# Top-8 scans over contiguous column segments, a reordered message table, and 30 slots in the first tile of a sparse graph kernel

## The chip, the cores and the metric

The kernel runs on one core of one Trainium2 chip. Its metric is device time in microseconds (us) of one execution; lower is better. A profile of one further execution gives the trace that all rows below are read from. The engines are TensorE (PE, with its weight loads as PEld), VectorE (DVE), ScalarE (ACT), GpSimd (POOL) and SyncE (SP, here only a queue that issues transfers).

## The reference

Four graph layers over N = 2048 nodes with D = 128 features share one adjacency matrix `adj` (2048 x 2048, float32, mostly zero, with node degrees that fall as the node number rises). The first three are dense products; the fourth needs a gelu per edge, and that is what the change is about:

```python
x = _layernorm(x + _L0_gnn_ref(...))   # relu(adj @ (x @ kernel) + bias)
x = _layernorm(x + _L1_gnn_ref(...))   # normalised adjacency @ (x @ weight)
x = _layernorm(x + _L2_gnn_ref(...))   # x @ W_self + (adj @ x / deg) @ W_neigh
# layer 3:
s = node_feats @ msg_w[:, :D].T
d = node_feats @ msg_w[:, D:].T
messages = gelu(s[:, None, :] + d[None, :, :] + msg_b)        # exact gelu
aggregated = einsum('ijd,ij->id', messages, adj)
new_feats = concatenate([node_feats, aggregated]) @ upd_w.T + upd_b
h = gelu(new_feats) + node_feats
out = layernorm(h) * ln_w + ln_b                              # and once more x + ..., layernorm
```

A message counts only where `adj[i, j]` is not zero.

## The kernel before, in words

The rows are taken in T = 16 tiles of 128. Tile 0 is special: its first 64 rows, the densest, are worked densely (one row of `adj` broadcast over all partitions, `dense`), and its last 64 rows are split in two halves each, so that 128 partitions hold 1024 columns apiece (`adjV`, QV = 2). The other 1920 rows are sorted by their number of entries on the chip (keys, ranks, a table `rows_by_rank` in memory, and from it the indices `perm`), and tiles 1 to 15 are taken in that order, by indirect loads of whole rows into `pack_in` (`load_rows`, L432, two buffers).

**Packing.** `pack(t)` on VectorE turns a tile's 128 rows into lists of at most SLOTS[t] entries: a column number (`jslot`) and a weight (`wslot`) per slot. It cuts the row into SEGS[t] segments. Segment g holds every SEGS[t]-th column, so that the scans read with a step of SEGS[t] words. For each segment one MAX8 takes the eight largest weights (L788) and one MAX_INDEX finds where they stand (L791; the profile calls it MATCH_VALUE_LOAD and FIND_INDEX8). Then 8 x SEGS[t] candidates are turned into sortable pairs (L795 to L803) and sorted by column, eight at a time, with MAX8 (L808) and MATCH_REPLACE (L812), which read `pairs` word after word.

**Edges.** For each slot GpSimd gathers, for all 128 rows of the tile, one row of the message table `msg_dst_rows` (L489). This table is d for every node, made on TensorE (`table_terms`), copied by ScalarE to `Dn` (L566) and stored by SP (L330) in four pieces. Slots go in groups of GW = 4 through a ring of RING = 8 buffers. For each group VectorE adds the source term (`add_source`, L936), ScalarE makes diagonal matrices of the weights (L683) and takes the gelu (L666), and TensorE sums the products (`sum_edges`).

**Order of the work.** All engines follow one list of steps, one per group. A step does, if due, one dense row (VectorE L923, ScalarE L660), then the group. At the last group of tile t VectorE calls `next_pack(t)`, that is `pack(t + 4)`. GpSimd's own list for tile t is: gather the node rows (L438), gather the slots of tile t (L489), `load_rows(t + 5)`, and after tiles 7, 11 and 15 scatter finished rows to `out` (L445). `load_rows(t + 5)` waits for `s_pfree`, which counts packs whose scans are over: it needs `pack(t + 3)`. Four steps after tiles 4, 8, 12 and 15 a quarter of the nodes gets its update (matrix product, gelu, two layernorms), which holds VectorE and ScalarE together.

`pack(0)` runs after the first layer and ahead of the ranks (L883 on VectorE, L600 on ScalarE; the ranks wait for both). `pack(1)` and `pack(2)` run between the layernorms of layer 1 and of layer 2, `pack(3)` right after those of layer 2, and `pack(4)` to `pack(15)` among the steps. If a row has more entries than SLOTS[t] or a segment eight or more, a flag makes the whole kernel fall into a dense version of layer 3 (`read_flag`).

## Time and profile before

| | us |
|---|---|
| median of 3 runs | 707.67 (705.6 to 709.1) |
| the profiled execution, its own time | 707.02 |
| its span, first to last instruction | 705.2 |
| VectorE busy | 538.2 (76%) |
| TensorE matmul busy | 414.9 (59%) |
| ScalarE busy | 352.6 (50%) |
| GpSimd busy | 352.5 (50%) |

The first 256 us hold the three dense layers, the sorting of rows and the first packs. The rest is layer 3. "Busy" is summed over the whole span, so that it tells little of a stage; an engine's idle time is read together with what ended it.

### The profile page before, as it was taken

Reading aid. Unit: us, or ns where it says so; the run is one execution under the profiler, and the core shown is the slowest. Engines: PE = TensorE matmul, PEld = TensorE weight load, DVE = VectorE, ACT = ScalarE, POOL = GpSimd, SP = SyncE. Lnnn points to the kernel's source line nnn. Section 1 sums busy time; section 2 is a strip of 40 time slices with the busy share of each in tenths; the row PEclk is TensorE's granted clock in tenths of the full one; section 3 lists DMA queues with packets and bytes.
Section 4 is the critical chain, followed back from the end, with each engine's and each line's share of the span. In section 5 each row is a group of like instructions: output and inputs, shape, how many; then the busy total and the mean of one; then the engine's idle time right before and its main releaser. Section 6 shows DMA issues by size and latency. Waiting matters only on the chain.

```text
span 705.2 us, 6415 instructions
## 1 busy us (share of the span) xinstructions
PE 414.9 (59%) x1566; PEld 232.0 (33%) x1582; DVE 538.2 (76%) x1613; ACT 352.6 (50%) x636; POOL 352.5 (50%) x400
## 2 busy tenths in 40 slices
PE   6999878979995889725544352723326433334440
PEld 2445435445443644412322231312113212222230
DVE  3873518964998495688668989898799999899843
ACT  0007654730230239937955764943658543756660
POOL 4010003255320037777777777777717766777321
PEclk9999998989997979977976957767587667677975
DMA  9996882003311025441382323332313333222100
GB/s 343 411 416 207 292 298 60 0 5 94 93 63 61 20 78 158 110 117 53 51 117 53 115 53 116 116 115 57 108 23 100 113 110 110 67 60 60 38 16 16
DMA packets 30210, 79.22 MB, mean 112 GB/s; under 512 B 8533, under 2 KB 18378, under 8 KB 24282
## 3 DMA queue, kind: packets, MB, share of 16 engines
q0 software_dynamic: 13456, 39.53, 20.8%
q1 hardware_dynamic: 15408, 38.73, 15.1%
q10 hardware_dynamic: 1306, 0.53, 0.3%
q8 instruction: 13, 0.21, 0.1%
q14 instruction: 27, 0.22, 0.1%
HBM read 73.33 MB, written 5.37 MB: 112 GB/s over the span
## 4 chain that ended last, share of the span: by engine, by line
DVE 37%; ACT 15%; POOL 14%; issue 13%; PE 11%; DMA 8%; POOLq 0%; DVEq 0%; SPq 0%; ACTq 0%
POOL adjT_sb L489 10%; PE ps L1012 10%; DVE cpos L791 9%; DVE cand L788 8%; ACT adjT_sb L660 7%; DVE adjT_sb L923 4%; DMA pack_in<-in_adj 4%; ACT adjT_sb L683 4%; DVE hid L883 3%; DVE keys L808 2%; POOL rows_by_rank L451 2%; DVE pairs L812 2%; ACT signs L530 1%; ACT adjT_sb L666 1%; DMA adjT_sb<-msg_dst_rows,jslot 1%
## 5 line engine op out<-in xcount | busy, mean ns | idle before, releaser
L489 POOL DMA_INDIRECT adjT_sb<-msg_dst_rows,jslot x269 | 261.1, 971 | 124.1 <-issue 78.0
L1012 PE MATMUL psB<-parts,sel_bf 128*128 128x512 bf16 x240 | 91.6, 475 | 204.8 <-DVE adjT_sb L923 200.9
L923 DVE SCALAR_TENSOR_TENSOR adjT_sb<-adjT_sb,psB 128x1024 f32<-128x1024 f32 x128 | 151.1, 1218 | 34.7 <-ACT adjT_sb L660 34.4
L660 ACT ACTIVATE adjT_sb<-adjT_sb 128x1024 f32<-128x1024 f32 x128 | 140.5, 1140 | 61.3 <-DVE adjT_sb L923 61.2
L1012 PE MATMUL ps<-adjT_sb,X 128*128 128x512 f32 x256 | 115.6, 608 | 6.7 <-DMA adjT_sb<-in_adjT 6.6
L1012 PEld LDWEIGHTS psB<-parts,sel_bf 128*128 128x128 bf16 x256 | 18.5, 106 | 253.2 <-DVE adjT_sb L923 248.2
L1012 PE MATMUL ps<-adjT_sb 128*128 128x128 f32 (+1 forms) x538 | 85.6, 310 | 25.0 <-ACT adjT_sb L666 24.9
L1012 PEld LDWEIGHTS ps<-adjT_sb 128*128 128x128 f32 x538 | 84.7, 227 | 42.3 <-issue 31.1
L791 DVE FIND_INDEX8 cpos<-cand,pack_in 128x8 uint32<-128x64 f32 (+3 forms) x160 | 76.0, 500 | 0.0
L683 ACT ACTIVATE adjT_sb<-ident,wslot 128x128 f32<-128x128 f32 x233 | 74.3, 389 | 0.0
L788 DVE MAX8 cand<-pack_in 128x8 f32<-128x64 f32 (+3 forms) x160 | 67.3, 496 | 6.5 <-DMA pack_in<-in_adj,perm 6.3
L1012 PEld LDWEIGHTS ps<-adjT_sb,X 128*128 128x128 f32 x256 | 49.2, 196 | 65.1 <-issue 64.6
L666 ACT ACTIVATE adjT_sb<-adjT_sb 128x512 f32<-128x512 f32 (+2 forms) x73 | 42.6, 586 | 45.9 <-DVE adjT_sb L936 45.9
L936 DVE TENSOR_TENSOR adjT_sb<-adjT_sb 128x512 f32<-128x512 f32 (+2 forms) x73 | 46.9, 647 | 17.9 <-DMA adjT_sb<-msg_dst_rows,jslot 16.4
L1012 PE MATMUL ps<-adjT_sb,U 128*128 128x512 f32 x128 | 57.8, 604 | 0.0
L416 POOL TENSOR_TENSOR xs<-xs,parts 128x1024 f32<-128x1024 f32 x4 | 8.5, 2123 | 74.9 <-ACT parts L550 74.9
L530 ACT ACTIVATE signs<-pack_in 128x2048 bf16<-128x2048 f32 (+1 forms) x16 | 29.7, 1856 | 17.1 <-DMA pack_in<-in_adj 16.6
L838 DVE TENSOR_TENSOR parts<-parts,adjT_sb 128x2048 f32<-128x2048 f32 x14 | 32.1, 2292 | 6.0 <-DMA adjT_sb<-in_adjT 6.0
L543 ACT ACTIVATE root<-mv,eps_ln 128x4 f32<-128x4 f32 x20 | 5.8, 292 | 60.2 <-DVE mv L741 60.2
L1012 PEld LDWEIGHTS ps<-adjT_sb,U 128*128 128x128 f32 x128 | 24.2, 195 | 26.6 <-issue 26.6
L432 POOL DMA_INDIRECT pack_in<-in_adj,perm x15 | 14.5, 965 | 36.4 <-DVE cpos L791 29.0
L445 POOL DMA_INDIRECT out<-adjT_sb,perm x15 | 15.3, 1021 | 32.2 <-DVE adjT_sb L750 28.3
(138 smaller groups left out, 502.3 us busy)
## 6 DMA issues: line engine op xcount, KB each, us to landing
adjT_sb<-in_adjT SPq DMA_DIRECT2D x16, 1024.0 KB, 8.1
pack_in<-in_adj SPq DMA_DIRECT2D x15, 1024.0 KB, 4.9
adjT_sb<-msg_dst_rows,jslot POOLq DMA_INDIRECT x269, 2.6
xs<-in_adj POOLq DMA_DIRECT2D x16, 128.0 KB, 3.5
node_rows<-adjT_sb SPq DMA_DIRECT2D x4, 512.0 KB, 3.1
msg_dst_rows<-adjT_sb SPq DMA_DIRECT2D x4, 256.0 KB, 2.3
node_rows<-X SPq DMA_DIRECT2D x4, 256.0 KB, 3.6
X<-in_x SPq DMA_DIRECT2D x1, 768.0 KB, 7.3
```

The costliest lines, as they stand in the source:

```text
L489: pl.indirect_dma_start(edge[:, g % RING, k, :], None, table, by_row(jslot[:, FIRST[g] + k:FIRST[g] + k + 1])).then_inc(s_gath[g % RING], 16)
L530: act.activation(signs[:, 0:w], pack_in[:, t % 2, 0:w], ACT.Sign, accum_out=plus[:, t:t + 1]).then_inc(s_plus, 1)
L660: act.activation(gel[:, h, :], dT[:, h * HW:(h + 1) * HW], ACT.Gelu, bias=sT[:, bass.ds(col, 1)] if not isinstance(col, int) else sT[:, co ...
L666: act.activation(e, e, ACT.Gelu).then_inc(s_edge, 1)
L683: ins = act.activation(diag[:, g % RING, k, 0:w], (ident if t else sel_f)[:, 0:w], ACT.Copy, scale=wslot[:, f + k:f + k + 1])
L788: ins = nc.vector.max(cand[:, 8 * g:8 * g + 8], src[:, g::nseg])
L791: ins = nc.vector.max_index(cpos[:, 8 * g:8 * g + 8], cand[:, 8 * g:8 * g + 8], src[:, g::nseg])
L838: ins = nc.vector.tensor_tensor(acc_rows, adjT_sb[:, 0, :] if J == 1 else acc_rows, adjT_sb[:, J, :], ALU.add)
L883: link(nc.vector.tensor_scalar(rank_junk[:, 0:KW[0]], psB[0][:, 0:KW[0]], keycol[:, k:k + 1], 0.0, ALU.is_gt, ALU.add, accum_out=above[:, ...
L923: nc.vector.scalar_tensor_tensor(out=junk[:, h, :], in0=gel[:, h, :], scalar=1.0, in1=psB[h][:, :], op0=ALU.mult, op1=ALU.mult, accum_out= ...
L936: nc.vector.tensor_tensor(e, e, (sxu[:, q % XR, 0:D] if t else SV).unsqueeze(1).to_broadcast([P, n, D]), ALU.add).then_inc(s_pair, 1)
L1012: return nc.tensor.matmul(out_, l, r, start=start, stop=stop)
```

## The change

The columns of `adj` are permuted on the way in (`adjS`), and the packs and the sorting pass read this copy. A segment is now a run of neighbouring words. The permutation spreads neighbouring nodes over the segments: place r*512 + b*32 + a*4 + c holds node c*512 + (16a + b)*4 + r. The message table is stored in the order of the places, so that the place found by a pack is the row number to gather. For this TensorE takes every fourth column of `XT` as weights, and SP stores each piece of the table with four transfers. SEGS is half as large for tiles 0, 1 and 4, twice as large for tile 6, and as before for the others; SLOTS[0] is 30 and no longer 36.

```diff
-SLOTS = [36, 42, 25, 21, 18, 16, 15, 14, 13, 12, 12, 11, 10, 9, 8, 7]
-SEGS = [16, 32, 16, 16, 16] + [8] * 5 + [4] * 6
-MAXC = 8 * max(SEGS)
+SLOTS = [30, 42, 25, 21, 18, 16, 15, 14, 13, 12, 12, 11, 10, 9, 8, 7]
+SEGS = [8, 16, 16, 16, 8, 8, 16, 8, 8, 8] + [4] * 6
+MAXS = max(SEGS)
+SB = 16
+SEGW = N // MAXS
+MAXC = 8 * MAXS
...
-                sp.dma_start(pack_in[:, t % 2, :], adj[t * P:(t + 1) * P, :]).then_inc(s_nat[t % 2], 16)
+                sp.dma_start(pack_in[:, t % 2, :], adjS[t * P:(t + 1) * P, :]).then_inc(s_nat[t % 2], 16)
...
+            spots = table.rearrange("(r b a c) d -> r c a b d", r=TC, b=SB, c=NC)
             for c in range(NC):
                 sp.wait_ge(s_Dnc, c + 1)
-                sp.dma_start(tiles(table)[:, c * TC:(c + 1) * TC, :], Dn[:, c * TC:(c + 1) * TC, :]).then_inc(s_tab, 16)
+                for r in range(TC):
+                    sp.dma_start(spots[r, c], Dn[:, c * TC + r, :]).then_inc(s_tab, 16)
...
-                pl.indirect_dma_start(pack_in[:, t % 2, :], None, adj, by_row(perm[:, t - 1:t])).then_inc(s_pin[t % 2], 16)
+                pl.indirect_dma_start(pack_in[:, t % 2, :], None, adjS, by_row(perm[:, t - 1:t])).then_inc(s_pin[t % 2], 16)
...
-            pl.wait_ge(s_tab, 16 * NC)
+            pl.wait_ge(s_tab, 16 * T)
...
+                L = (N if t else N // QV) // nseg
+                by_seg = lambda v: v.rearrange("p (s k) -> p s k", k=8)
+                first = by_seg(seg_f[:, :])[:, 0:nseg * (L // SEGW):L // SEGW, :]
...
-                    ins = nc.vector.max(cand[:, 8 * g:8 * g + 8], src[:, g::nseg])
+                    ins = nc.vector.max(cand[:, 8 * g:8 * g + 8], src[:, g * L:(g + 1) * L])
...
-                    ins = nc.vector.max_index(cpos[:, 8 * g:8 * g + 8], cand[:, 8 * g:8 * g + 8], src[:, g::nseg])
+                    ins = nc.vector.max_index(cpos[:, 8 * g:8 * g + 8], cand[:, 8 * g:8 * g + 8], src[:, g * L:(g + 1) * L])
...
-                link(nc.vector.scalar_tensor_tensor(out=col, in0=p, scalar=float(nseg * 2 ** JSHIFT), in1=seg_f[:, 0:C],
+                link(nc.vector.scalar_tensor_tensor(out=by_seg(col), in0=by_seg(p), scalar=float(2 ** JSHIFT), in1=first,
                                                     op0=ALU.mult, op1=ALU.add))
...
-                    t = c * TC + i
-                    ins = mm(ps[2][:, i * D:(i + 1) * D], XT[:, t * P:(t + 1) * P], wts[:, MDST, :])
+                    ins = mm(ps[2][:, i * D:(i + 1) * D], XT[:, c * CW + i:(c + 1) * CW:TC], wts[:, MDST, :])
...
+    spot = np.arange(N)
+    r, b, a1, c = spot // CW, spot // (N // TC // SB) % SB, spot // NC % (P // SB), spot % NC
+    adjS = a["adj"][:, c * CW + (a1 * SB + b) * TC + r]
```

Three places show how the lists of instructions change. The first is VectorE's list from `perm` on, which is `pack(1)`, before:

```order
L894 TENSOR_SCALAR perm<-ids 128x15
L788 MAX cand<-pack_in 128x8 x32
L791 MAX_INDEX cpos<-cand,pack_in 128x8 x32
L795 SCALAR_TENSOR_TENSOR cwork<-cpos,seg_f 128x256
L797 TENSOR_SCALAR cjunk,found<-cand 128x256
L798 TENSOR_SCALAR keys,over<-cand 128x32
L799 SCALAR_TENSOR_TENSOR jbits<-cand,cwork 128x256
```

and the same place in the changed kernel, where line numbers are those of its own file:

```order
L902 TENSOR_SCALAR perm<-ids 128x15
L796 MAX cand<-pack_in 128x8 x16
L799 MAX_INDEX cpos<-cand,pack_in 128x8 x16
L803 SCALAR_TENSOR_TENSOR cwork<-cpos,seg_f 128x128
L805 TENSOR_SCALAR cjunk,found<-cand 128x128
L806 TENSOR_SCALAR keys,over<-cand 128x16
L807 SCALAR_TENSOR_TENSOR jbits<-cand,cwork 128x128
```

Sixteen scans of each kind are gone, and everything on the candidates is half as wide.

The second is SP's queue around the table store (L330 before, L335 in the changed kernel), before:

```order
L325 DMA ids<-rows_by_rank 128x15x16
L330 DMA msg_dst_rows<-adjT_sb 128x4x128 x4
L333 DMA node_rows<-X 128x4x128
L337 DMA adjT_sb<-adjT_sb 64x128 x2
L338 DMA node_rows<-adjT_sb 128x4x256
```

and now:

```order
L328 DMA ids<-rows_by_rank 128x15x16
L335 DMA msg_dst_rows<-adjT_sb 8x16x128 x16
L338 DMA node_rows<-X 128x4x128
L342 DMA adjT_sb<-adjT_sb 64x128 x2
L343 DMA node_rows<-adjT_sb 128x4x256
```

Sixteen transfers stand where four stood, each a quarter as large and with a destination in three dimensions; the stores of the node rows come behind them as before.

The third is GpSimd's queue at the first gathers, before:

```order
L432 DMA pack_in<-in_adj,perm 128x2048 x2
L489 DMA adjT_sb<-msg_dst_rows,jslot 128x128 x36
L432 DMA pack_in<-in_adj,perm 128x2048
L438 DMA adjT_sb<-node_rows,perm 128x384
L489 DMA adjT_sb<-msg_dst_rows,jslot 128x128 x42
```

and now:

```order
L437 DMA pack_in<-in_adjS,perm 128x2048 x2
L494 DMA adjT_sb<-msg_dst_rows,jslot 128x128 x30
L437 DMA pack_in<-in_adjS,perm 128x2048
L443 DMA adjT_sb<-node_rows,perm 128x384
L494 DMA adjT_sb<-msg_dst_rows,jslot 128x128 x42
```

Six gathers of the first tile are gone, and with them one step; the rest of GpSimd's queue is as it was.

## Rows read from the trace of the kernel before

**Rows 1.** The chain that ended last: shares of the span by line

```profile
POOL adjT_sb L489 10%; PE ps L1012 10%; DVE cpos L791 9%; DVE cand L788 8%; ACT adjT_sb L660 7%; DVE adjT_sb L923 4%; DMA pack_in<-in_adj 4%; ACT adjT_sb L683 4%; DVE hid L883 3%; DVE keys L808 2%; POOL rows_by_rank L451 2%; DVE pairs L812 2%; ACT signs L530 1%; ACT adjT_sb L666 1%; DMA adjT_sb<-msg_dst_rows,jslot 1%
```

**Rows 2.** VectorE's groups by form: count, busy us, mean ns, idle before

```profile
L791 DVE FIND_INDEX8 cpos<-cand,pack_in 128x8 uint32<-128x512 f32 x24 | 24.7, 1048 | 0.0
L788 DVE MAX8 cand<-pack_in 128x8 f32<-128x512 f32 x24 | 24.3, 1080 | 0.0
L791 DVE FIND_INDEX8 cpos<-cand,pack_in 128x8 uint32<-128x256 f32 x40 | 23.5, 608 | 0.0
L788 DVE MAX8 cand<-pack_in 128x8 f32<-128x256 f32 x40 | 21.3, 603 | 0.0
...
L791 DVE FIND_INDEX8 cpos<-cand,pack_in 128x8 uint32<-128x128 f32 x48 | 16.4, 365 | 0.0
L788 DVE MAX8 cand<-pack_in 128x8 f32<-128x128 f32 x48 | 13.5, 363 | 0.1
...
L808 DVE MAX8 keys<-pairs 128x8 f32<-128x128 f32 x30 | 7.3, 286 | 0.5
...
L812 DVE MATCH_REPLACE8 pairs<-keys,pairs 128x128 f32<-128x128 f32 x22 | 5.9, 276 | 0.0
L808 DVE MAX8 keys<-pairs 128x8 f32<-128x256 f32 x12 | 4.5, 418 | 0.2
...
L812 DVE MATCH_REPLACE8 pairs<-keys,pairs 128x256 f32<-128x256 f32 x10 | 4.0, 409 | 0.0
```

**Rows 3.** The chain in order of time, the scans of pack(1): start, us, what

```profile
176.24 5.55 DVE cand L788 x32
181.81 7.73 DVE cpos L791 x33
```

**Rows 4.** Timeline, ScalarE and VectorE where the ranks end: start, us, what

```profile
144.49 0.29 ACT L600 ACTIVATION_READ_ACCUMULATOR signs<-psB,keycol 128x1 f32 x1
...
145.29 0.08 DVE L883 DVE_READ_ACCUMULATOR hid<-psB,keycol 128x1 f32 x1
```

**Rows 5.** Timeline of TensorE in layer 2, 206 to 234 us

```profile
206.41 7.03 PE L1012 MATMUL ps<-adjT_sb,X 128*128 128x512 f32 x16
...
223.84 1.11 PE L1086 MATMUL ps<-ident,X 128*128 128x128 f32 x4 [8.62 <-DVE X L750]
...
224.75 8.88 PE L1012 MATMUL ps<-adjT_sb,X 128*128 128x512 f32 x16
```

**Rows 6.** Transfers: issues, size each, median us from issue to landing

```profile
msg_dst_rows<-adjT_sb SPq DMA_DIRECT2D x4, 256.0 KB, 2.3
...
out<-adjT_sb SPq DMA_DIRECT2D x1, 64.0 KB, 1.5
```

**Rows 7.** Timeline of GpSimd: first gather, longest wait among the steps, last gather

```profile
256.18 0.95 POOL L489 DMA_INDIRECT adjT_sb<-msg_dst_rows,jslot  x1 [42.38 <-DMA msg_dst_rows<-adjT_sb]
...
525.79 0.95 POOL L432 DMA_INDIRECT pack_in<-in_adj,perm  x1 [14.82 <-DVE cpos L791]
...
660.16 0.95 POOL L489 DMA_INDIRECT adjT_sb<-msg_dst_rows,jslot  x1 [0.30 <-issue]
```

**Rows 8.** Waits of GpSimd for the scans: us in total, times, longest

```profile
POOL pack_in L432 <- DVE cpos L791: 29.0, 4, 14.8
```

**Rows 9.** Timeline of GpSimd: last gathers of tiles 2, 6 and 11

```profile
390.78 0.95 POOL L489 DMA_INDIRECT adjT_sb<-msg_dst_rows,jslot  x1 [0.30 <-issue]
...
489.40 0.95 POOL L489 DMA_INDIRECT adjT_sb<-msg_dst_rows,jslot  x1 [0.31 <-issue]
...
606.42 0.95 POOL L489 DMA_INDIRECT adjT_sb<-msg_dst_rows,jslot  x1 [0.30 <-issue]
```

**Rows 10.** The chain in order of time: scans that follow tiles 2, 6, 11

```profile
397.93 4.18 DVE cand L788 x8
...
517.35 3.95 DVE cand L788 x4
...
629.74 3.93 DVE cand L788 x4
```

More of the change, by code:

```diff
@@ L81, with build @@
 SCATTER_AFTER = [7, 11, T - 1, T - 1]
-def build(nc, x, adj, adjV, adjT, w0, b0, w1, w_self, w_neigh, msg_src, msg_dst, msg_b,
+def build(nc, x, adj, adjS, adjV, adjT, w0, b0, w1, w_self, w_neigh, msg_src, msg_dst, msg_b,
           upd_x, upd_agg, upd_b, ln_w, ln_b, out):
@@ L365, in _ @@
                 pl.memset(m[:, :], v).then_inc(s_pchain, 1)
-            pl.iota(seg_i, pattern=[[1, max(SEGS)], [0, 8]], base=JBASE, channel_multiplier=0).then_inc(s_pchain, 1)
+            pl.iota(seg_i, pattern=[[SEGW, MAXS], [0, 8]], base=JBASE, channel_multiplier=0).then_inc(s_pchain, 1)
             pl.iota(ids[:, :, :], pattern=[[P, NS], [0, 16]], base=P, channel_multiplier=1).then_inc(s_const, 1)
@@ L401, in _ @@
                 pl.wait_ge(s_pchain, n)
-                pl.memset(quarter[q * GV:(q + 1) * GV, :], float(q)).then_inc(s_pchain, 1)
+                pl.memset(quarter[q * GV:(q + 1) * GV, :], float(q * (N // QV))).then_inc(s_pchain, 1)
                 n += 1
@@ L830, in pack @@
                     link(nc.vector.tensor_scalar(cwork[:, 0:K], jtop[:, 0:K], float(JBASE), 0.0, ALU.subtract, ALU.max))
-                    ins = nc.vector.tensor_scalar(j, cwork[:, 0:K], float(QV), quarter[:, :], ALU.mult, ALU.add)
+                    ins = nc.vector.tensor_scalar(j, cwork[:, 0:K], 1.0, quarter[:, :], ALU.mult, ALU.add)
                 ins.then_inc(s_packed, 1)
@@ L1284 @@
     row = lambda v: v.reshape(1, -1)
+    spot = np.arange(N)
+    r, b, a1, c = spot // CW, spot // (N // TC // SB) % SB, spot // NC % (P // SB), spot % NC
+    adjS = a["adj"][:, c * CW + (a1 * SB + b) * TC + r]
     arrays = {
-        "x": a["x"], "adj": a["adj"], "adjT": a["adj"].T,
-        "adjV": a["adj"][P - GV:P].reshape(GV, N // QV, QV).transpose(2, 0, 1).reshape(P, N // QV),
+        "x": a["x"], "adj": a["adj"], "adjS": adjS, "adjT": a["adj"].T,
+        "adjV": adjS[P - GV:P].reshape(GV, QV, N // QV).transpose(1, 0, 2).reshape(P, N // QV),
         "w0": a["L0_gnn_kernel"], "b0": row(a["L0_gnn_bias"]), "w1": a["L1_gnn_weight"],
```

## The prediction

> **What bounds the kernel now.** I read the chain that ended last first, then VectorE's groups by form, then the timelines of GpSimd, VectorE and TensorE around each wait. The chain's shares by line [rows 1] put GpSimd's gathers (L489) first with 10%, but the scans of the packs (L791 and L788) hold 9% and 8%: some 120 us of a 705.2 us span. The scans of 128 and more elements are busy for 123.7 us in all [rows 2], so nearly every scan is on the path. The forms [rows 2] then show what a scan costs, and the timelines of GpSimd [rows 7 to 9] show what is second: from its first gather at 256.18 us to its last at 660.16 us it has 303 transfers to issue, and it waits there only for three of the scans' ends.
>
> **The scans.** MAX8 reads 256 elements of `pack_in` in 603 ns with a step of 8 words, and 256 elements of `pairs`, word after word, in 418 ns [rows 2]. At 128 elements (step 16) it is 363 against 286 ns. From 128 to 256 elements the contiguous form grows by 132 ns, 1.03 ns per element, the stepped one by 240 ns, 1.9 ns per element. FIND_INDEX8 has no contiguous form in this trace. Its nearest rows are MATCH_REPLACE8, which also compares a stream with eight values: 276 and 409 ns, against 365 and 608 ns. I take these for it; the other bound is that it gains nothing. For 512 elements I extend both contiguous lines by 256 elements: 682 and 675 ns, against 1080 and 1048.
>
> That gives each pack's scans: 4 x 512 elements save 4 x (0.398 + 0.373) = 3.1 us (six packs, 10 to 15); 8 x 256 save 8 x (0.185 + 0.199) = 3.1 (packs 5, 7, 8, 9); 16 x 128 save 2.7 (packs 2, 3). Where SEGS changes I count the pitch, since scans overlap by some 80 ns: pack(1) takes 5.55 + 7.73 = 13.3 us [rows 3] and will take 16 x (0.206 + 0.27) = 7.6, so 5.7 less, and its six sorting rounds and small operations on half as many candidates some 2.9 less, by the same slope. pack(0) saves 2.9 and some 2 more in sorting (four rounds instead of five), pack(4) 4.2 + 1. pack(6) goes from 8 x 256 to 16 x 128 with twice the candidates: 1.4 less and 0.8 more.
>
> A rule of the Trainium skill speaks against a part of this. "SBUF — State Buffer", section "Door 1: The DMA port swizzle", says that accesses in one 16-byte line run at full rate and that float32 may step by 4 words for free. By it packs 10 to 15, which step by exactly 4, would gain nothing. The row at 512 elements speaks otherwise: 477 ns above the one at 256, 1.86 ns per element, as at a step of 8. I follow the row, and keep the rule as a rival.
>
> **Stage one, to the first gather at 256.18 us.** The saving of pack(0) is hidden: the ranks that follow need ScalarE's half too, which ends at 144.8 us, while VectorE ends at 145.4 [rows 4]. So 0.6 us of it counts. pack(1) and pack(2) together save 5.7 + 2.9 + 2.7 = 11.3 us. The layernorms of layer 2 behind them come that much earlier, and TensorE, which waited 8.62 us for the first of them until 223.84 us [rows 5], will not wait at all: its work ends at 215.2 us, or 214.6 with the 0.6. So 9.2 us of 11.9 count. The surplus buys something else: 16 matmul records took 7.03 us after a busy stretch and 8.88 us after that wait [rows 5]. Without the wait I take the short one, with the transposes ahead of them 2.2 us. Together 11.4 us. pack(3) lies beside the table store and counts nothing here.
>
> What this stage pays: the table store. Its last piece landed 2.3 us after its issue; a 64 KB transfer lands in 1.5 us [rows 6]. Four of these cost between 1.5 (side by side, 0.8 less) and 6.0 us (one after another, 3.7 more); issues follow each other closely on SP's queue, so I take 1 us more. By "DMA: Bandwidth & Descriptors", section "Why a DMA increments its semaphore by 16 and not by 1", the engines of a transfer are the largest number up to 16 that divides the slowest dimension of both sides, here 8 for the new 8 x 16 x 128 destination. By that rule the part of the transfer above its fixed cost would double and the sum be about 1 us worse. The strided weights of `table_terms` have no row. The last chunk's eight records of 128 columns are an eighth of the 8.88 us in [rows 5], 1.1 us; between nothing and a doubling I take 0.5. Stage one therefore gives 11.4 - 1.5, rounded to 10 us.
>
> **Stage two, first to last gather.** GpSimd's queue holds 303 transfers (269 gathers, 11 row loads, 15 node rows, 8 scatters) in 404.9 us, and waits for scans in it. The list of waits has four with 29.0 us [rows 8]: one of 9.8 us lies ahead of this stage, the others are 14.8 [rows 7], 2.0 and 2.4. Without the usual 0.3 us before each issue that is 18.3 us. That leaves 1.276 us per transfer. Six gathers fewer: 297 x 1.276 = 378.9, 26.0 us less if it never waits. Does it? What counts is how late VectorE is: after tile 2 it starts the next scans at 397.93, 6.2 us after the last gather of the tile ended at 391.7; after tile 6 it is 27.0 us late, after tile 11 22.4 [rows 9, 10]. Packs 6 to 9 save 0.6 + 3 x 3.1 = 9.9, but in the light tile 5 VectorE would then wait for gathers, so I count 8.7 less by tile 6: 18.3 us. The wait of 14.82 us at `load_rows(12)` shrinks by that 8.7 and by pack(10)'s own 3.1, to 3.0. The two other waits, 2.0 and 2.4 us, vanish. So 26.0 - 3.0 = 23.0 us.
>
> **The tail.** After the last gather the kernel needs 44.1 us (661.1 to 705.2), a good part of it because VectorE is still late. With GpSimd's stalls shorter by 15.3 and VectorE faster by 8.7 + 5 x 3.1 until tile 11, the lateness of 22.4 becomes about 14, and pack(15) takes 3.1 more off: 11.5 us less. The floor is the landing of a gather plus a step, some 5 us, so I count 10.5. The rest, the update of the last tiles and the scatters, stays.
>
> **Sum**: 705.2 - 10 - 23.0 - 10.5 = 661.7 us of span. The profiled execution's own time is 1.8 us above its span, which gives 663.5, and the median of the runs shown is 0.65 us above that execution: **664 us**, 6% faster.
>
> What costs nothing: the sorting pass before the ranks reads `adjS` with the same transfers of the same size; the stores of the node rows come 1 us later, and GpSimd needs them after 31 transfers, 39.6 us after its first gather, where it was 37 before. The trace shows no wait for them, so the cover lost is at most 7.7 us plus that 1 us; if it were all needed, GpSimd would wait as long, and the steps behind it.
>
> **The rivals.**
> *FIND_INDEX8 gains nothing from contiguity, MAX8 does* (14%). For it: no row shows the contiguous form. Against it: both kinds show the same excess with a step. Stage one still gives 10 (pack(1) and (2) save 8.6, and 9.2 with the 0.6 is what TensorE can use). In stage two VectorE saves half: lateness after tile 6 of 22, a wait of 8.3 us, 17.7 us of gain; in the tail 4.5. 705.2 - 32.2 + 1.8 + 0.65 = 675.5 us.
> *Steps of 4 words are free* (6%), which is how the 16-byte line of the Trainium skill's page "SBUF — State Buffer" would act here. For it nothing in the trace; against it the slope from 256 to 512 elements. Packs 10 to 15 save nothing: the waits are 14.8 - 8.7 = 6.1 and the old 2.0 and 2.4, so stage two gives 26.0 - 9.9 = 16.1 and the tail nothing. 681.5 us.
> *The step has nothing to do with it* (7%): the difference in rows 2 would be one of `pack_in` against `pairs`. Then only counts change: pack(1) saves 3.2 + 2.9, stage one gives 6, the six gathers 7.5, and pack(6) costs 1.9 more. About 696 us. It is the case in which the change doesn't do what it says; against it, tile and form differ in nothing else that a row shows.
> *Slower* (2%): a half row of tile 0 with a 31st entry, or a segment with an eighth, sets the flag. Then all 2048 rows run densely, 2048 elements each on VectorE, by the 1.03 ns per element of [rows 2] at least 2.1 us a row, so 4.3 ms more. Counted in the input, the fullest half row has 30 entries and the fullest segment 7, so the flag stays down for this draw; it decides from one entry more.
>
> **How the numbers follow.** The forecast, with its bounds, holds 68%: 654 us at best (stage one 12.4, no wait at all, tail 13) to 671. The four rivals hold 29%, and 3% are for what I don't see, which I count as no change or slower. The range goes from 654 over the FIND_INDEX8 case to 682, where 68, 14 and 6 less some misses lie within. Changes under 0.5% (3.5 us) can't be told from none here. Faster: 95%, same 2%, slower 3%.
>
> **What the profile after would show.** MAX8 from `pack_in` at 128, 256 and 512 elements near 286, 418 and 682 ns, and FIND_INDEX8 near 276, 409 and 675. TensorE's transposes (L1086) near 214.6 us without a wait for VectorE. The first gather near 246 us, the last near 627. GpSimd's waits for scans in stage two near 3 us. A tail of some 34 us after the last gather. The forecast is wrong if the scans don't shorten by form, if ScalarE or TensorE ends the waits among the steps so that VectorE's savings are only idle time there, or if the first gather comes much later than 246 because of the sixteen stores.

## The result and the profile after

| | before | after |
|---|---|---|
| median | 708.38 us (705.6 to 709.48, 4 runs) | 668.62 us (667.66 to 670.57, 4 runs) |
| ratio, 95% interval | | 0.9434 [0.9399, 0.947] |
| profiled execution: own time, span | 707.02, 705.2 | 670.57, 668.7 |
| VectorE busy | 538.2 | 480.0 |

The kernel is 5.7% faster, 4.6 us above the 664 forecast. In the chain that ended last (shares of the span by engine and by line) the two kinds of scan, 17% together before [rows 1], are 9% now. GpSimd's gathers (L494), the first line before too, have grown from 10% to 14%:

```profile
POOL 21%; DVE 21%; ACT 19%; PE 16%; issue 15%; DMA 7%; SPq 0%; POOLq 0%; DVEq 0%; ACTq 0%
POOL adjT_sb L494 14%; PE ps L1020 12%; ACT adjT_sb L665 6%; DVE cpos L799 5%; DVE adjT_sb L931 4%; DVE cand L796 4%; ACT adjT_sb L688 4%; DMA pack_in<-in_adjS 4%; PE psB L1020 3%; POOL rows_by_rank L456 2%; DMA xs<-in_adj 2%; ACT signs L605 2%; ACT signs L535 2%; ACT adjT_sb L671 1%; POOL xs L423 1%
```

VectorE's groups by form (count, busy us, mean ns) answer to [rows 2]. Every scan of `pack_in` now costs what the contiguous neighbours cost before:

```profile
L799 DVE FIND_INDEX8 cpos<-cand,pack_in 128x8 uint32<-128x128 f32 x72 | 18.9, 283 | 0.0
L799 DVE FIND_INDEX8 cpos<-cand,pack_in 128x8 uint32<-128x512 f32 x24 | 16.0, 685 | 0.0
L799 DVE FIND_INDEX8 cpos<-cand,pack_in 128x8 uint32<-128x256 f32 x40 | 15.9, 419 | 0.0
L796 DVE MAX8 cand<-pack_in 128x8 f32<-128x512 f32 x24 | 14.8, 679 | 0.0
L796 DVE MAX8 cand<-pack_in 128x8 f32<-128x128 f32 x72 | 14.4, 276 | 6.2 <-DMA pack_in<-in_adjS,perm 6.2
L796 DVE MAX8 cand<-pack_in 128x8 f32<-128x256 f32 x40 | 13.5, 411 | 0.0
```

GpSimd's timeline, first gather, longest wait for scans, last gather, answers to [rows 7]:

```profile
252.95 0.96 POOL L494 DMA_INDIRECT adjT_sb<-msg_dst_rows,jslot  x1 [47.19 <-DMA msg_dst_rows<-adjT_sb]
...
502.95 0.94 POOL L437 DMA_INDIRECT pack_in<-in_adjS,perm  x1 [0.85 <-DVE cpos L799]
...
633.62 0.95 POOL L494 DMA_INDIRECT adjT_sb<-msg_dst_rows,jslot  x1 [0.31 <-issue]
```

The wait of 14.82 us is down to 0.85, and it is the only one for scans left. The last gather comes 26.5 us earlier, but the first one only 3.2 us. TensorE's timeline in layer 2 answers to [rows 5]; its last line is the first piece of `table_terms`:

```profile
216.45 0.60 PE L1094 MATMUL ps<-ident,X 128*128 128x128 f32 x4
216.89 7.03 PE L1020 MATMUL ps<-adjT_sb,X 128*128 128x512 f32 x16
...
229.41 1.90 PE L1020 MATMUL ps<-wts,adjT_sb 128*128 128x128 f32 x8
```

The transposes start 7.4 us earlier and without the wait of 8.62 us, and the sixteen records behind them take 7.03 us instead of 8.88. The first piece of `table_terms`, at 239.12 us before, starts at 229.41. So by 229 us a gain of 9.7 us was there; of it 6.5 us were spent between there and 252.95.

### The profile page after: what moved, and what is told of

The parts are those of the page before. It is cut to its first block, busy times and chain, and to the rows that moved or that the text cites. A ratio compares the mean times of both kernels' runs of the same rounds, so it can differ in the third digit from the quotient of the medians.

```text
span 668.7 us, 6309 instructions
## 1 busy us (share of the span) xinstructions
PE 425.3 (64%) x1555; PEld 241.1 (36%) x1570; DVE 480.0 (72%) x1534; ACT 352.2 (53%) x629; POOL 348.3 (52%) x394
## 3 DMA queue, kind: packets, MB, share of 16 engines
q0 software_dynamic: 13264, 39.14, 20.5%
## 4 chain that ended last, share of the span: by engine, by line
POOL 21%; DVE 21%; ACT 19%; PE 16%; issue 15%; DMA 7%; SPq 0%; POOLq 0%; DVEq 0%; ACTq 0%
POOL adjT_sb L494 14%; PE ps L1020 12%; ACT adjT_sb L665 6%; DVE cpos L799 5%; DVE adjT_sb L931 4%; DVE cand L796 4%; ACT adjT_sb L688 4%; DMA pack_in<-in_adjS 4%; PE psB L1020 3%; POOL rows_by_rank L456 2%; DMA xs<-in_adj 2%; ACT signs L605 2%; ACT signs L535 2%; ACT adjT_sb L671 1%; POOL xs L423 1%
## 5 line engine op out<-in xcount | busy, mean ns | idle before, releaser
L494 POOL DMA_INDIRECT adjT_sb<-msg_dst_rows,jslot x263 | 256.9, 977 | 127.0 <-issue 78.6
L1020 PE MATMUL ps<-adjT_sb 128*128 128x128 f32 (+1 forms) x526 | 88.9, 323 | 30.5 <-ACT adjT_sb L671 30.5
L1020 PEld LDWEIGHTS ps<-adjT_sb 128*128 128x128 f32 x526 | 88.0, 239 | 47.1 <-issue 34.0
L1020 PEld LDWEIGHTS psB<-parts,sel_bf 128*128 128x128 bf16 x256 | 17.5, 104 | 214.2 <-DVE adjT_sb L931 210.4
L944 DVE TENSOR_TENSOR adjT_sb<-adjT_sb 128x512 f32<-128x512 f32 (+3 forms) x72 | 46.1, 643 | 33.4 <-DMA adjT_sb<-msg_dst_rows,jslot 29.5
L799 DVE FIND_INDEX8 cpos<-cand,pack_in 128x8 uint32<-128x128 f32 (+2 forms) x136 | 50.8, 394 | 0.0
L671 ACT ACTIVATE adjT_sb<-adjT_sb 128x512 f32<-128x512 f32 (+3 forms) x72 | 41.7, 580 | 13.8 <-DVE adjT_sb L944 13.8
L796 DVE MAX8 cand<-pack_in 128x8 f32<-128x128 f32 (+2 forms) x136 | 42.7, 387 | 6.2 <-DMA pack_in<-in_adjS,perm 6.2
L419 POOL DMA_DIRECT2D xs<-in_adj x16 | 8.3, 527 | 43.9 <-DMA adjT_sb<-in_adjT 40.6
```

The lines of the kernel that those rows point to most:

```text
L494: pl.indirect_dma_start(edge[:, g % RING, k, :], None, table, by_row(jslot[:, FIRST[g] + k:FIRST[g] + k + 1])).then_inc(s_gath[g % RING], 16)
L671: act.activation(e, e, ACT.Gelu).then_inc(s_edge, 1)
L796: ins = nc.vector.max(cand[:, 8 * g:8 * g + 8], src[:, g * L:(g + 1) * L])
L799: ins = nc.vector.max_index(cpos[:, 8 * g:8 * g + 8], cand[:, 8 * g:8 * g + 8], src[:, g * L:(g + 1) * L])
L944: nc.vector.tensor_tensor(e, e, (sxu[:, q % XR, 0:D] if t else SV).unsqueeze(1).to_broadcast([P, n, D]), ALU.add).then_inc(s_pair, 1)
L1020: return nc.tensor.matmul(out_, l, r, start=start, stop=stop)
```

## The experiments

Executions differ early on: the load of rows by rank (GpSimd's first transfer into `pack_in`) starts between 167.8 and 174.7 us in the profiles below, ahead of nearly all that the change touches. So I cut each profile into three parts: A from that load to the first gather, B from the first to the start of the last gather, C from there to the end of the span. The column "to last copy" is a piece of A, from that load to ScalarE's table load, which follows the copy of the message table's last piece; "to gather" is the rest of A, the last piece's way to memory. Medians and ratios are from timed runs.

| run | median us | ratio to before, 95% | A | to last copy | to gather | B | C |
|---|---|---|---|---|---|---|---|
| before | 708.38 | | 86.0 | 83.4 | 2.6 | 404.0 | 45.0 |
| changed | 668.62 | 0.9434 [0.9399, 0.947] | 81.1 | 76.7 | 4.4 | 380.7 | 35.1 |
| r1_again | 669.24 | 0.9425 [0.9399, 0.9452] | 79.4 | 75.2 | 4.3 | 380.8 | 35.1 |
| r2_weights | 666.17 | 0.9374 [0.9341, 0.9406] | 75.8 | 71.4 | 4.4 | 381.1 | 35.6 |
| r3_store | 667.85 | 0.9411 [0.9381, 0.9441] | 79.3 | 76.7 | 2.6 | 380.9 | 35.7 |
| r4_both | 663.85 | 0.9355 [0.9319, 0.9391] | 74.7 | 72.1 | 2.6 | 380.2 | 36.1 |
| r5_slots36 | 675.16 | 0.9532 [0.9456, 0.9609] | 80.8 | 76.4 | 4.3 | 386.0 | 33.7 |
| r6_step_all | 707.93 | 1.0002 [0.996, 1.0045] | 87.3 | 83.0 | 4.3 | 402.8 | 44.4 |
| r7_step_late | 686.97 | 0.9702 [0.9627, 0.9777] | 79.2 | 74.8 | 4.4 | 388.5 | 45.3 |
| r8_half | 662.75 | 0.9346 [0.9263, 0.9429] | 80.7 | 76.4 | 4.3 | 377.3 | 32.4 |
| r9_again | 669.5 | 0.9453 [0.9399, 0.9507] | 79.5 | 75.1 | 4.3 | 379.4 | 35.2 |
| r10_split | 665.07 | 0.9397 [0.9361, 0.9434] | 75.6 | 71.4 | 4.2 | 380.8 | 35.7 |
| r11_sp8 | 670.24 | 0.9478 [0.9437, 0.9519] | 80.6 | 71.0 | 9.6 | 379.5 | 35.6 |
| r12_layout | 684.08 | 0.9668 [0.963, 0.9706] | 87.1 | 82.8 | 4.3 | 385.4 | 34.0 |

A program's A, B and C repeat within 1.6 us (changed, r1_again, r9_again). r1 to r4, r5 to r8 and r9 to r12 ran on three occasions, where before had medians of 710.5, 707.71 and 708.93, so differences of medians across them are uncertain by some 3 us; those of B and C are firmer. My theory was that the forecast's steps hold and that stage one is short because two of its prices were too low, the strided weights and the sixteen stores. The rivals: the early clock alone, or something else in the stage.

**r1_again.** The changed kernel once more, without an edit, beside the next three.

> The changed kernel once more, as the reference for the others of this job and as a second profile. In the first profile the steps up to the ranks, which the change doesn't touch, ended 1.7 us later than before (first row load by rank at 171.88 us against 170.21) beside a stretch from 60 to 70 us with a granted TensorE clock of 0.62 against 1.00. Theory A (that was this execution, not the change): the time is again near 668 us, and a second profile has that row load near 170 us in at least some executions. Rival B (the change or its extra input delays the loads): it stands at 172 again.

669.24 us, A 79.4. The row load by rank starts at 168.74 us here, so the 1.7 us by which it was late in the changed kernel's profile need not come from the change. A is 1.6 us shorter too, and the products on TensorE between the first and the second piece of the table show where. In the changed kernel

```profile
233.42 0.63 PE L1020 MATMUL psB<-wts,YT 128*128 128x128 f32 x2
```

and in r1_again

```profile
230.18 0.39 PE L1020 MATMUL psB<-wts,YT 128*128 128x128 f32 x2
```

Seven such pairs in a row took 0.63 us each there and 0.39 us here.

**r2_weights.** `table_terms` reads its weights word after word.

```diff
-                    ins = mm(ps[2][:, i * D:(i + 1) * D], XT[:, c * CW + i:(c + 1) * CW:TC], wts[:, MDST, :])
+                    ins = mm(ps[2][:, i * D:(i + 1) * D], XT[:, (c * TC + i) * P:(c * TC + i + 1) * P], wts[:, MDST, :])
```

> The changed kernel with the table terms' weights read word after word again, so that the rows of the message table belong to other nodes than the packs ask for (values differ, work and sizes don't). Theory A (the strided weight loads cost what the trace shows: 1.90 us instead of 1.05 for the eight records of the first chunk, and about 1 us in each of the next two, all of it on the path to the first gather): 2 to 4 us faster than the changed kernel, first gather 2 to 4 us earlier. Rival B (as in the prediction, 0.5 us for the last chunk alone): at most 1 us.

The table's rows then stand under the wrong nodes. A is 75.8, 3.7 us less than in r1_again, all of it ahead of the last copy; the median is 3.1 us lower. TensorE's timeline of r2_weights, the first three of the four pieces:

```profile
231.56 1.05 PE L1020 MATMUL ps<-wts,adjT_sb 128*128 128x128 f32 x8
...
236.30 1.06 PE L1020 MATMUL ps<-wts,adjT_sb 128*128 128x128 f32 x8
...
238.14 1.13 PE L1020 MATMUL ps<-wts,adjT_sb 128*128 128x128 f32 x8 [0.78 <-ACT adjT_sb L571]
```

and the two pieces that follow the first one of the changed kernel:

```profile
236.64 2.03 PE L1020 MATMUL ps<-wts,adjT_sb 128*128 128x128 f32 x8
...
239.44 2.21 PE L1020 MATMUL ps<-wts,adjT_sb 128*128 128x128 f32 x8 [0.78 <-ACT adjT_sb L571]
```

Eight products with weights taken at every fourth column need 1.90 to 2.21 us in the first three pieces, with neighbouring columns 1.05 to 1.13. From the first piece to ScalarE's table load it is 14.0 us here (231.56 to 245.57), 19.2 in the changed kernel (229.41 to 248.57), 17.5 in r1_again and 17.4 in r9_again (232.43 to 249.85), which is the changed kernel on the occasion of r10_split. With neighbouring columns it was 14.5 in before and in r4_both: there the last four transposes took 1.11 us, and 0.66 here. So the stride itself costs some 3 us, and up to 0.5 more goes with the transposes' clock. The changed kernel's 1.6 us on top are the slower products shown above. Its windows (us, busy time and count of each engine, granted clock in the third last column, 1.00 for 2.4 GHz and 0.50 for 1.2) have a mean clock between the two levels, where r9_again had 1.00 in both:

```profile
230.00:236.00 6.00, 4.64 (x23) 4.45 (x23) 1.29 (x5) 1.27 (x3) 0.00 (x0) 0.75 0.16 44
236.00:242.00 6.00, 4.87 (x21) 4.42 (x19) 3.07 (x13) 1.51 (x3) 0.00 (x0) 0.78 0.10 25
```

Of the nine profiles with strided weights four show these slower products (changed, r3_store, r5_slots36, r8_half), of the five with neighbouring columns none. Whether the stride brings the clock down is not shown.

**r3_store.** Four stores of the old form in place of sixteen.

```diff
-                for r in range(TC):
-                    sp.dma_start(spots[r, c], Dn[:, c * TC + r, :]).then_inc(s_tab, 16)
+                sp.dma_start(tiles(table)[:, c * TC:(c + 1) * TC, :], Dn[:, c * TC:(c + 1) * TC, :]).then_inc(s_tab, 16)
...
-            pl.wait_ge(s_tab, 16 * T)
+            pl.wait_ge(s_tab, 16 * NC)
```

> The changed kernel with the message table stored by four transfers in the old order (the gathers then fetch rows of other nodes; work and sizes are the same). Theory A (the last four stores cost 4.4 us from the last copy to the first gather, against 2.6 before): 1.8 us faster, first gather 1.8 us earlier. Rival B (the prediction's 1 us): 1 us.

The way from the last copy to the gather is 2.6 us as before, against 4.4: the stores cost 1.8 us. The median (1.4 us below r1_again's, with overlapping runs) and A (79.3 against 79.4) can't show it, as this profile has the slower products ahead of the last copy and r1_again has not. The groups of issues (ns shortest/median/longest, first to last start) say why; in the changed kernel

```profile
L335 SPq DMA_DIRECT2D msg_dst_rows<-adjT_sb x16: 570/570/739, 232.0 to 250.4; - x16
```

and in r3_store

```profile
L334 SPq DMA_DIRECT2D msg_dst_rows<-adjT_sb x4: 359/360/371, 232.4 to 248.9; - x4
```

Three issues stand ahead of the last one, at some 0.6 us each: 1.8 us. The last 64 KB piece itself takes as long to its reader as 256 KB did before: 2.55 us from issue to gather (250.4 to 252.95), against 2.6.

**r4_both.** Both edits together.

> Both of the above together: the table as before the change, all else as after. Theory A (the two costs add, and nothing else holds the first gather back): 4 to 6 us faster than the changed kernel, so about 663 us, and the first gather 4 to 6 us earlier, near 247 to 249 us or, with the 1.7 us of the early steps taken off, 246. Rival B (the lower clock from 232 us on comes from something else, such as TensorE's idle time there, and stays): 3 us or less.

663.85 us and A 74.7. The forecast's gain of this stage ahead of its two prices was 11.4 us. Of it 0.6 lies ahead of the row load, and so outside A: 86.0 - 10.8 is 75.2. With both edits A is 4.7 us shorter than in r1_again, 3.0 ahead of the last copy and 1.7 behind it, so the two edits account for what stage one lacks there. The changed kernel's own profile lacks 1.6 us more, the slower products.

**r5_slots36.** Only the slots of tile 0 go back.

```diff
-SLOTS = [30, 42, 25, 21, 18, 16, 15, 14, 13, 12, 12, 11, 10, 9, 8, 7]
+SLOTS = [36, 42, 25, 21, 18, 16, 15, 14, 13, 12, 12, 11, 10, 9, 8, 7]
```

> The changed kernel with SLOTS[0] back at 36. Theory A (GpSimd's queue bounds the steps from first to last gather, 381.6 us for 297 transfers in the profile after): six gathers more at 1.276 us, so 7.7 us slower than the changed kernel, near 677 us, all of it between first and last gather; the fifth sorting round of pack(0) stays hidden. Rival B (VectorE and ScalarE bound the steps): under 4 us.

5.9 us slower than r1_again's median, which ran on another occasion; by the two ratios it is 7.6. B grows by 5.3 and C shrinks by 1.4, which fits a VectorE with more time to catch up. The parts give 3.9 us, less than the six gathers' 7.7, and the medians don't decide between the two.

**r6_step_all.** Packs 1 to 15 scan with a step again, from `adj` in its own order, and the flag is kept down; all else stays as in the changed kernel. The column numbers found are then wrong.

```diff
+FIRST_STEP = 1
...
-                pl.indirect_dma_start(pack_in[:, t % 2, :], None, adjS, by_row(perm[:, t - 1:t])).then_inc(s_pin[t % 2], 16)
+                pl.indirect_dma_start(pack_in[:, t % 2, :], None, adj if t >= FIRST_STEP else adjS, by_row(perm[:, t - 1:t])).then_inc(s_pin[t % 2], 16)
...
+                SEG = lambda g: src[:, g::nseg] if t >= FIRST_STEP else src[:, g * L:(g + 1) * L]
...
-                    ins = nc.vector.max(cand[:, 8 * g:8 * g + 8], src[:, g * L:(g + 1) * L])
+                    ins = nc.vector.max(cand[:, 8 * g:8 * g + 8], SEG(g))
...
-                    ins = nc.vector.max_index(cpos[:, 8 * g:8 * g + 8], cand[:, 8 * g:8 * g + 8], src[:, g * L:(g + 1) * L])
+                    ins = nc.vector.max_index(cpos[:, 8 * g:8 * g + 8], cand[:, 8 * g:8 * g + 8], SEG(g))
...
```

> The changed kernel with the packs 1 to 15 scanning with a step of as many words as there are segments, over rows of adj in its own order; counts of scans, slots and gathers stay, and the flag is held at zero. Columns found are then wrong. Theory A (a step of more than one word costs VectorE as in the trace of before: 603 against 411 ns at 256 elements): the scans take 363, 603 and 1080 ns again and the time is some 30 us longer than the changed kernel's, near 699 us (the prediction gave 696 for this case). Rival B (pack_in is slower than pairs for another reason than the step): no change in the scans, 669 us.

707.93 us, no difference from before (1.0002 [0.996, 1.0045]), more than I expected: 39 us go with the step. GpSimd's waits are back; in this kernel

```profile
POOL pack_in L438 <- DVE cpos L801: 31.7, 5, 15.1
```

against one of 0.85 us in the changed kernel (one of the five, 6.35 us, lies ahead of B). Without contiguous scans the six gathers fewer bring B only 1.2 us, from 404.0 to 402.8: what is not gathered is waited for. The smaller SEGS bring 3.5 us by the first piece of the table, and the weights and the stores take 4.8 behind it, so A is 87.3 against 86.0.

**r7_step_late.** The same edit for tiles 10 to 15 alone (FIRST_STEP = 10), without the hold on the flag. They step by exactly 4 words.

> The changed kernel with a step of 4 words (16 bytes) in the scans of packs 10 to 15 alone; the columns found are then wrong in these tiles. Theory A (a step of 4 words costs as any other, and VectorE has little slack beside GpSimd): scans of 512 elements take 1080 and 1048 ns instead of 679 and 685, 18.6 us more of VectorE's time, and the kernel is 13 to 18 us slower, 681 to 686 us. Rival B (steps within 16 bytes are free): no change. Rival C (the scans slow down but lie in VectorE's slack beside GpSimd): slower by less than 6 us.

686.97 us, 1 us beyond the range I gave, and 17.7 above r1_again's median: 7.8 us of it in B and 10.2 in C. VectorE's forms at 512 elements:

```profile
L801 DVE FIND_INDEX8 cpos<-cand,pack_in 128x8 uint32<-128x512 f32 x24 | 24.7, 1048 | 0.0
L798 DVE MAX8 cand<-pack_in 128x8 f32<-128x512 f32 x24 | 24.2, 1067 | 0.0
```

and at 256, contiguous in the same run, 418 and 411 ns. The tile is `pack_in` in both: the rival by which tile and not step decides is out, and so is the one by which steps of 4 are free.

**r8_half.** The scans of tiles 4 to 15 (both kinds) read half a segment each, so that entries in the other half are left out, and the flag is kept down.

```diff
-                    ins = nc.vector.max(cand[:, 8 * g:8 * g + 8], src[:, g * L:(g + 1) * L])
+                    ins = nc.vector.max(cand[:, 8 * g:8 * g + 8], src[:, g * L:g * L + (L // 2 if t >= FIRST_LATE else L)])
...
```

> The changed kernel with packs 4 to 15 scanning only the first half of each segment (entries in the other half are left out; slots and gathers stay as many, and the flag is held at zero): some 2.1 us less of VectorE's time in each of 12 packs, 25 us in all. Theory A (after the change GpSimd's queue is the bound among the steps, and VectorE's further savings only shorten how late it is at the end): first to last gather stays within 1 us of 381 us, the tail of 34 us loses 0 to 5, so 664 to 669 us. Rival B (VectorE and ScalarE still set the pace): 10 us or more faster, below 659 us.

VectorE is spared half the elements of twelve packs, and the kernel gains 6.5 us over r1_again, 3.5 of it in B and 2.7 in C. That is 1 us below the 664 to 669 I gave, and B moved by more than the 1 us I allowed, though by far less than the rival wanted. VectorE's waits (us in total, times, longest) say whom it waits for instead; in r8_half

```profile
DVE adjT_sb L944 <- DMA adjT_sb<-msg_dst_rows,jslot: 50.0, 24, 6.0
```

and in the changed kernel

```profile
DVE adjT_sb L944 <- DMA adjT_sb<-msg_dst_rows,jslot: 29.5, 16, 3.8
```

Most of what VectorE is given (some 25 us by my expectation) it spends waiting for gathers, 20.5 us more than in the changed kernel. After the change GpSimd's queue sets B but for some 3 us.

**r9_again, r10_split, r11_sp8.** r2 to r4 change the table and so leave out a part of what it must hold. This version keeps all of it. A tile of weights in natural order holds node c*512 + i*128 + 64h + 4b + r in partition 64h + 4b + r, so each half tile goes to places in a 16 x 4 pattern, in a store of 32 KB.

```diff
-                    ins = mm(ps[2][:, i * D:(i + 1) * D], XT[:, c * CW + i:(c + 1) * CW:TC], wts[:, MDST, :])
+                    ins = mm(ps[2][:, i * D:(i + 1) * D], XT[:, (c * TC + i) * P:(c * TC + i + 1) * P], wts[:, MDST, :])
...
+            spots = table.rearrange("(r b i h c) d -> h i c b r d", r=TC, b=SB, i=TC, h=2)[0]
...
+                    sp.dma_start(spots[r, c], Dn[0:P // 2, c * TC + r, :]).then_inc(s_tab, 16)
...
+            halves = table.rearrange("(r b i h c) d -> h i c b r d", r=TC, b=SB, i=TC, h=2)[1]
+            for c in range(NC):
+                pl.wait_ge(s_Dnc, c + 1)
+                for i in range(TC):
+                    pl.dma_start(halves[i, c], Dn[P // 2:P, c * TC + i, :]).then_inc(s_tabp, 16)
...
```

The diff is that of r10_split, which has the first half tiles on SP's queue and the second ones on GpSimd's; r11_sp8 has all on SP's, two after another; r9_again is the changed kernel on the same chip.

> The changed kernel once more, as the measure for the other three runs on this chip. Both theories: 666 to 671 us, first gather 79 to 82 us after the row load by rank.

> Full computation in the same table order. table_terms takes its weights word after word again, each stored tile then holds 2 x 64 rows whose places lie in a 16 x 4 pattern, and eight stores of 32 KB bring in a piece: four from SP's queue, four from GpSimd's, which waits there anyway. If the strided weights are the miss of stage one (my theory), they give back 4 to 5 us as they did alone (first gather 76 to 77 us after the row load instead of 79 to 81), and four stores per queue cost what four cost now: 664 to 666 us. Rival: stage one is late for another reason (the copies or the stores set it), and smaller, more numerous stores through GpSimd's queue cost what the weights give: no difference from the changed kernel, 667 to 671 us.

> The same with all eight stores of a piece on SP's queue. If the issue time on the queue counts (360 to 570 ns each), the last piece needs four issues more, 1.4 to 2.3 us after the split version: 666 to 668 us. If only the landing counts, it equals the split version.

r10_split runs at 665.07 us (663.99 to 666.34), r9_again at 669.5 (666.87 to 673.17): 4.4 us less, no overlap, and the fastest kernel here that does the whole computation. Its A is 75.6, near r2_weights' 75.8. Splitting the last piece's eight issues over two queues costs what four cost on one: 4.2 us from copy to gather. GpSimd's timeline in r10_split:

```profile
241.60 2.02 POOL L487 DMA_DIRECT2D msg_dst_rows<-adjT_sb  x4 [3.53 <-ACT adjT_sb L578]
245.57 1.01 POOL L501 DMA_INDIRECT adjT_sb<-msg_dst_rows,jslot  x1 [1.95 <-DMA msg_dst_rows<-adjT_sb]
```

r11_sp8 loses all of it again, 5.2 us above r10_split where I expected 1.4 to 2.3. SP's timeline (start, us, count) shows what I left out:

```profile
227.92 20.38 SPq L336 DMA_DIRECT2D msg_dst_rows<-adjT_sb  x32
248.34 0.58 SPq L339 DMA_DIRECT2D node_rows<-X  x1
```

32 issues in 20.4 us are 0.64 us each, so a piece takes 5.1 us to issue. The copies of the second, third and fourth piece end at about 233, 235 and 240 us. The queue is still busy with the third when the fourth is ready. Backlog and four more issues make the 5.3 us by which the way to the gather grows (9.6 against 4.2).

**r12_layout.** The changed kernel with SEGS and SLOTS of before in all tiles but tile 6, scans contiguous.

```diff
-SLOTS = [30, 42, 25, 21, 18, 16, 15, 14, 13, 12, 12, 11, 10, 9, 8, 7]
-SEGS = [8, 16, 16, 16, 8, 8, 16, 8, 8, 8] + [4] * 6
+SLOTS = [36, 42, 25, 21, 18, 16, 15, 14, 13, 12, 12, 11, 10, 9, 8, 7]
+SEGS = [16, 32, 16, 16, 16, 8, 16, 8, 8, 8] + [4] * 6
```

> The changed kernel with the segment and slot counts of before (36 slots and 16 segments for tile 0, 32 segments for tile 1, 16 for tile 4, 8 for tile 6), scans still contiguous. It separates contiguity from the counts. By the terms of the prediction: the six gathers give back some 6 us as they did alone; pack(1) has 32 scans of each kind at 64 elements instead of 16 at 128, by the pitch slope 32 x (0.140 + 0.142) = 9.0 instead of 7.6 us, and 2.9 us more of sorting and small operations, nearly all ahead of layer 2's layernorms, of which about 4 count; tile 4 and tile 6 some 1 to 2 us, mostly hidden. Theory (GpSimd and stage one set the end): 678 to 681 us. Rival (counts of segments don't matter beyond the slots, since the surplus of VectorE covers them): 673 to 676 us, as with 36 slots alone.

684.08 us, 3 us beyond the range I gave, and far from the rival's 673 to 676: the counts matter. (Tile 6 keeps its 16 segments here, against what my expectation says.) Of the 14.6 us against r9_again, six gathers are some 5.9 (r5_slots36); the segments are the remaining 8.7, as uncertain as that. A grows by 7.7, since the transposes wait for VectorE again. TensorE's timeline of r12_layout:

```profile
222.30 1.12 PE L1094 MATMUL ps<-ident,X 128*128 128x128 f32 x4 [5.54 <-DVE X L755]
```

Scans of 64 elements are no bargain either:

```profile
L799 DVE FIND_INDEX8 cpos<-cand,pack_in 128x8 uint32<-128x64 f32 x48 | 9.4, 219 | 0.0
L796 DVE MAX8 cand<-pack_in 128x8 f32<-128x64 f32 x48 | 6.3, 209 | 6.0 <-DMA pack_in<-in_adjS,perm 6.0
```

Half the elements save only a quarter of the time of one scan (283 and 276 ns at 128), and twice as many are needed.

## Why the prediction was nearly right, point by point

*The scans.* Their forms came as forecast. Forecast 286, 418 and 682 ns for MAX8, measured 276, 411 and 679; forecast 276, 409 and 675 for FIND_INDEX8, measured 283, 419 and 685. Right within 4% (form by form at most 10 ns). The form nobody had run, FIND_INDEX8 over contiguous words, behaves as MATCH_REPLACE8 did. Whoever had taken "gains nothing" for it would have said 675.5. One reading in front of this sum was too strong: the scans' 17% of the chain are some 120 us, but with the segments of 64 elements and the value loads all scans were busy for 155.7 us before, so three quarters of them were on the path and not nearly all.

*Steps of 4 words.* The Trainium skill's page "SBUF — State Buffer", section "Door 1: The DMA port swizzle", says that one can stride for free by 4 words in float32; it also says that each access which crosses to a new 16-byte line pays, and with a step of 4 words every access does. r7_step_late disagrees with the first and fits the second: 1067 and 1048 ns against 679 and 685. For these two operations the measurement decides, and the slope of [rows 2] was the right guide.

*Stage two.* From first gather to the end of the last one: forecast 404.9 to 381.9, measured 381.6 (252.95 to 634.57). Two errors of 2 us cancel in it: GpSimd waits for scans 0.85 us and not 3.0, and a transfer takes 1.283 us and not 1.276 on average. That the stage came out to 0.3 us is in part luck. The time per transfer still holds small waits for TensorE and the ring, which I had divided over all transfers.

*The tail.* Forecast 44.1 to 33.6, measured 34.1 (634.57 to 668.7).

*Stage one: here a term failed.* The relief was right. From the row load to the end of pack(2)'s sorting VectorE needed 11.0 us less (forecast 11.3), and the transposes, forecast at 214.6 us without a wait, came at 216.45, of which 1.67 us is that execution's lateness (row load at 171.88, not 170.21). The records behind them took the 7.03 us I chose. The 0.6 us of pack(0) lie ahead of the row load, where executions differ by 7 us, so that no profile can show them. But the first gather came at 252.95 and not near 246.

The failed term is "the strided weights of `table_terms`", priced at 0.5 us from the thought that an eighth of a row's 8.88 us could at most double. It measured 3.1 us: 14.46 us from the first piece to the table load before, 17.53 in r1_again. I had counted the last piece only, and for it the price held: 2.24 us strided (r9_again) against 2.07 (r10_split), both at a lowered clock. But there are four pieces, and each of the first three takes 0.85 to 1.08 us longer and passes that on by way of ScalarE's copy of it. Behind the first, TensorE's other products wait 1.36 us for a copy of ScalarE (L544) that stands in its list behind the piece's own. The third piece needs the PSUM buffer that the second one's copy empties. Behind the third, ScalarE's square root, VectorE's layernorm and TensorE's transposes follow in a row; in r9_again

```profile
245.16 1.12 PE L1094 MATMUL ps<-ident,X 128*128 128x128 f32 x4 [2.24 <-DVE X L755]
```

From one piece to the next and from the last to the table load it is 5.58, 2.81, 6.14 and 2.89 us in r9_again, and 4.74, 1.83, 4.71 and 2.72 in r10_split: 0.84 + 0.98 + 1.43 + 0.17 = 3.4 us. In the 1.43 are 0.47 us of these transposes, which took 0.65 us in r10_split but 1.11 in before, with neighbouring columns, so that part is not the stride's.

The second term, the stores, was 1.8 us against 1. The execution's lateness (1.7), the weights above their price (3.1 - 0.5 = 2.6), the slower products at the lowered clock (1.6) and the stores above their price (0.8) make 6.7 us, against 6.8 by which the first gather missed 246.2. The clock alone did not do it: r9_again and r10_split both had a granted clock of 1.00 from the first piece to the end of the third, and over this stretch r9_again is already 2.8 us behind. r4_both takes the two prices away and reaches A 74.7. The prediction named a first gather much later than 246 "because of the sixteen stores" as a sign of being wrong. It was much later, but the stores are the smaller part of it.

The store came out 0.8 us above my price, and the three issues account for its 1.8 us by themselves. By the Trainium skill's page "DMA: Bandwidth & Descriptors", section "Why a DMA increments its semaphore by 16 and not by 1", the new destination would be served by 8 engines. The prediction's estimate from it was 1 us more; no run here separates the number of engines.

*Own time and median.* I added 2.45 us to the span for the median. This time the profiled execution was the slowest of four, and the median lay at its span, which hid a part of the miss: the span fell by 36.5 us, forecast 43.5. That the median missed by 4.6 us and not by 7 is luck.

*Rivals.* FIND_INDEX8 without gain is refuted by its rows in the profile after, free steps of 4 by r7_step_late, and "the step has nothing to do with it" by r6_step_all and r7_step_late. The flag stayed down. r6_step_all is also the state of which the last of these speaks, the new counts at the old cost of a scan, and it took 707.93 us where the prediction's sum for it gave 696. That sum counted the six gathers' 7.5 us in full, which GpSimd then spent waiting, and gave stage one 6 us, where A grew by 1.3.

*What the change is made of.* With the counts of before (but for tile 6), contiguous scans bring 24.8 us (r12_layout against its before, 708.93). The new counts without them bring nothing beyond what the weights and stores cost (r6_step_all), some 4.8 us, which are in both figures. Together they bring 39.4 (r9_again). The gains do not add, and the waits suggest why: fewer gathers are worth something only when GpSimd does not wait for VectorE, and the freed VectorE is worth more when GpSimd's list is shorter.

## What to carry to other kernels

Price a scan by its form and step from the rows at hand, at two lengths: the slope tells whether the step costs, and a sibling operation's row can stand in for one that is missing. When the cost of a layout is moved somewhere else (here to the weights and the stores of a table), count it for every piece in the chain of copies it sits in, and not for the last piece alone. For many small stores ahead of a reader count the issues per queue and the backlog, and use an idle queue.

## What the runs showed of the hardware

- A step of 4, 8 or 16 float32 costs MAX8 and FIND_INDEX8 much the same per element: 1067 and 1048 ns against 679 and 685 at 512 elements (step 4, r7_step_late), 603 and 608 against 411 and 419 at 256 (step 8), 363 and 365 against 276 and 283 at 128 (step 16), the stepped ones of the latter two by [rows 2].
- Weights read at every fourth column: eight 128-column products take 1.90 us and not 1.05 at the full granted clock. Where the granted clock was 0.50 (the last piece) it is 2.24 in r9_again against 2.07 in r10_split: there the stride costs 0.17 us.
- An issue on SP's queue took 360 ns for a store of 128 x 4 x 128 and 570 ns for one of 8 x 16 x 128, four times smaller; 32 of 16 x 4 x 128 followed each other at 0.64 us. On GpSimd's queue the latter took 512 ns.
